# Attention: the second head's operand halves are fetched at the end of the odd job, and the round trip of the row maxima is split into a way out and a way back seven steps later

## The chip, the cores and the metric

One core of one Trainium2 chip runs the whole program. The metric is the device time of one execution in microseconds (us), from the first to the last instruction. The engines are called as in the profile: PE is the matmul engine (TensorE, its weight loads are PEld), DVE is VectorE, ACT is ScalarE, POOL is GpSimd, SP is SyncE. Here SP does no arithmetic: it issues nearly all DMAs of the attention, strictly in the order of its program, and waits on semaphores between them.

## The reference, cut to what matters

A token mixer of four layers, then a causal attention of 16 heads of 64 columns over 2 sequences of 2048 tokens, then a routed feed-forward of 8 experts. All in float32. Only the attention is touched:

```python
T, N_HEAD, HEAD_SIZE = 2048, 16, 64          # B = 2 sequences
latent_kv = x @ w_kv_down
k, v = split(latent_kv @ w_kv_up); q = x @ w_q
att = einsum('bqhd,bkhd->bhqk', q, k) * HEAD_SIZE ** -0.5
att = softmax(where(causal, att, -inf), axis=-1)
y = einsum('bhqk,bkhd->bqhd', att, v).reshape(B, T, HD) @ w_out
h = h + y
```

## The kernel before

**Jobs.** A job is one head of one sequence. 8 pairs of heads times 2 sequences times 2 heads are 32 jobs, g = 0 to 31. Four jobs (`hh` = 0 to 3) form a round of the loop: sequence 0 head 0, sequence 0 head 1, sequence 1 head 0, sequence 1 head 1. An even job is a pair's first head, an odd job its second. A job -1 ahead of the loop prepares job 0.

**Steps.** A job has NS = 40 steps, one for each 128-key tile kc below or on the diagonal of each 512-query block qb: 4 + 8 + 12 + 16. The steps on the diagonal are 512, 384, 256 and 128 columns wide. In its step s PE does, in this order:
- the scores of step s + LAG, LAG = 4 (L1347, L1348, two matmuls into `ps_s`). From step 36 on these are the scores of steps 0 to 3 of the next job, so the last scores of job g are made in step 35;
- what `weave` has put at this step for the **next** job: in odd jobs the projections "proj" of q and k for the next sequence or pair (L1402, L1405), in even jobs values "v" (L1414), and in both the 40 units "max" (L1430: queries times keys, from which DVE takes the row maxima at L1308 and L1312);
- the values of step s (L1359, L1360, L1362, three matmuls into `ps_o`).

**Splits.** Operands are held as a high and a low half. ACT rounds the exponentials of the scores (L1245, L1249), DVE or POOL forms the low half (L1327, L1178), POOL masks the diagonal tiles and rounds the rest (L1191, L1195).

**Placing.** The projections give both heads of a pair at once, into `parts` (ACT L1230 the high, DVE L1291 the low half). In the odd job SP copies the first head's halves of each 512-query block c into `q_both[0]` and `k_both[0]` (`place_first`, four DMAs, L1093 to L1100) and parks the second head's in the DRAM tensor `attention_second` (L1102). In the next, even, job SP fetches them from there into `q_both[1]` and `k_both[1]` (`place_second`, four DMAs for each of four blocks, L1110 to L1114). `placed[c]` counts both. PE waits for it before the first unit "max" of block c (the first units of an even job are at its step 2, those of block 1 at step 5, of an odd job at steps 6 and 9).

**Turning.** When all units of a block are reduced, DVE writes the negated maxima, 128 x 4 numbers (L1320, `max_step`). `turn` writes them to DRAM as one row of 512 (L1122, four bytes at a time), waits until that has landed (L1125, counter `max_out`), and reads the row into a row of `q_both` (L1126, counter `turned`). The scores of block c of the next job wait for `turned[c]` (its block 3 is first used in step 20, by the scores of step 24).

**Order on SP.** SP walks through the same steps: at each the items of `weave`, then the store of an output block at the ends of the blocks (steps 3, 11, 23, 39). By `weave` the maxima of blocks 0 to 3 end in steps 4, 11, 22 and 37 of an even job and in 8, 14, 24 and 37 of an odd one. `place_first` stands at steps 2, 5, 8 and 11 of the odd job, `place_second` four times at step 0 of the even one. The queue of SP is what ties these together: a wait holds all that follows it.

Of the kernel before, what the change touches and what calls it, by code (L numbers as in the profile page):

```python
# [5 lines left out]
P = 128  # L6
F32 = mybir.dt.float32
# [845 lines left out]
def build_attention(nc, d, x_t, c_t, o_t, sums, max_row, second):  # L853
# [19 lines left out]
    HD = P // 2  # L873
    VW = HD + 2
    SCALE = float(HD) ** -0.5
    QB = 512
    NQB, NKC, NQT = T // QB, T // P, T // P
# [4 lines left out]
    NS = len(STEPS)  # L882
# [4 lines left out]
    JOBS = PAIRS * HEADS_PER_ROUND  # L887
    LAG = 4
    S_RING, E_RING, O_RING, M_RING = 2, 5, 2, 4
    DIAGONAL = [kc >= KPQ * qb for qb, kc in STEPS]  # L890
    BELOW = [s for s in range(NS) if not DIAGONAL[s]]
    ACT_ROUNDS = [s for n, s in enumerate(BELOW) if n % 3 != 2]
# [4 lines left out]
    with ExitStack() as ctx:  # L897
# [20 lines left out]
        q_hl, q_hm = [t[:, 0, :] for t in q_both], [t[:, 1, :] for t in q_both]  # L918
# [31 lines left out]
        max_out = [steps(f"at_max_out{c}", 16) for c in range(NQB)]  # L950
        turned = [steps(f"at_turned{c}", 16) for c in range(NQB)]
# [3 lines left out]
        placing_begun = sem("at_placing_begun")  # L955
# [3 lines left out]
        s_full = steps("at_s_full", NS)  # L959
# [45 lines left out]
        def weave(hh, rnd, runs, more):  # L1005

            at = {s: [] for s in range(NS)}
            if not more:
                return at
            after = NP + NP // 2
            if hh % 2 == 1:

                for n in range(NP):
                    at[n + n // 2].append(("proj", n, n // 2 + n % 2 * NQB))
                    at[n + n // 2 + 1].append(("low", n, n // 2))
                for c in range(NQB):  # L1020
                    at[3 * c + 2].append(("place", c, c))
                ready = [3 * c + 6 for c in range(NQB)]
            else:

                at[0] += [("place", c, c) for c in range(NQB)]
                ready = [2 + c for c in range(NQB)]
            if projects_values(hh, rnd, runs):
                for c in range(NQB):
                    at[after + 1 + 2 * c].append(("v", c, c))
                    at[after + 2 + 2 * c].append(("v_split", c, c))  # L1030

            first, last = ready[0], NS - 2
            for n, (i, u) in enumerate(UNITS):
                s = max(first + n * (last - first) // NU, ready[i // KPQ])
                at[s].append(("max", n, (i, u)))
                if i % KPQ == KPQ - 1 and u == i // KPQ:
                    at[s].append(("max_end", u, u))
            return at

        def fills(todo):  # L1040
# [27 lines left out]
        @block.sync  # L1068
        def _(sp):
            def load_qk(pair):  # L1070
                one = bass.ds(pair, 1)
                sp.dma_start(w_q[:], d["w_q"][one].rearrange("a p k n -> (a p) k n")).then_inc(w_qk_in, 16)
                sp.dma_start(w_k[:], d["w_k"][one].rearrange("a p n -> (a p) n")).then_inc(w_qk_in, 16)

            def load_v(pair):
                sp.dma_start(w_v[:], d["w_v"][bass.ds(pair, 1)].rearrange("a p n -> (a p) n")).then_inc(w_v_in, 16)

            def store(g, hh, rnd, qb):
                b, h = hh // 2, hh % 2
                cols = slice(b * T + qb * QB, b * T + (qb + 1) * QB)  # L1080
                i = qb % O_RING
                sp.wait_ge(o_copied.sem, o_copied.done(g, qb + 1))
                sp.dma_start(o_t[bass.ds(rnd * P + h * HD, HD), cols], o_sb[i][0:HD, :]).then_inc(o_stored[i], 16)
                sp.dma_start(sums[bass.ds(rnd * 2 + h, 1), cols], o_sb[i][HD:HD + 1, :]).then_inc(o_stored[i], 16)

            def place_first(g, hh, j, c):

                t, cs = parts[c % 2][:].bitcast(F32), slice(c * QB, (c + 1) * QB)
                own, other = slice(0, HD), slice(HD, P)
                sp.wait_ge(s_full.sem, s_full.done(g - 1))  # L1090
                sp.sem_inc(placing_begun, 1)
                sp.wait_ge(hi_ready.sem, hi_ready.done(j, 2 * c + 1))
                sp.dma_start(q_both[0][own, :, cs].bitcast(F32),  # L1093
                             t[own, Q_HI:Q_HI + 1, :].broadcast_to([HD, 2, QB])).then_inc(placed[c].sem, 16)
                sp.wait_ge(lo_ready.sem, lo_ready.done(j, 2 * c + 1))
                sp.dma_start(q_both[0][other, 0, cs].bitcast(F32), t[own, Q_LO, :]).then_inc(placed[c].sem, 16)
                sp.wait_ge(hi_ready.sem, hi_ready.done(j, 2 * c + 2))
                sp.dma_start(k_both[0][other, 0, cs].bitcast(F32), t[own, K_HI, :]).then_inc(placed[c].sem, 16)
                sp.wait_ge(lo_ready.sem, lo_ready.done(j, 2 * c + 2))
                sp.dma_start(k_both[0][own, :, cs].bitcast(F32), t[own, K_HI:K_LO + 1, :]).then_inc(placed[c].sem, 16)  # L1100
                sp.wait_ge(placed[c].sem, placed[c].done(g))
                sp.dma_start(second[c], t[other, :, :]).then_inc(kept[c].sem, 16)  # L1102

            def place_second(g, hh, j, c):
                t, cs = second[c], slice(c * QB, (c + 1) * QB)
                own, other = slice(HD, P), slice(0, HD)
                sp.wait_ge(s_full.sem, s_full.done(g - 1))
                sp.sem_inc(placing_begun, 1)
                sp.wait_ge(kept[c].sem, kept[c].done(j))
                sp.dma_start(q_both[1][own, :, cs].bitcast(F32),  # L1110
                             t[:, Q_HI:Q_HI + 1, :].broadcast_to([HD, 2, QB])).then_inc(placed[c].sem, 16)
                sp.dma_start(q_both[1][other, 0, cs].bitcast(F32), t[:, Q_LO, :]).then_inc(placed[c].sem, 16)
                sp.dma_start(k_both[1][other, 0, cs].bitcast(F32), t[:, K_HI, :]).then_inc(placed[c].sem, 16)
                sp.dma_start(k_both[1][own, :, cs].bitcast(F32), t[:, K_HI:K_LO + 1, :]).then_inc(placed[c].sem, 16)  # L1114

            def turn(g, hh, c):

                hn, cs = (hh + 1) % 2, slice(c * QB, (c + 1) * QB)
                row = (1 - hn) * HD
                sp.wait_ge(max_step.sem, max_step.done(g + 1, c + 1))  # L1120
                sp.wait_ge(s_full.sem, s_full.done(g - 1))
                sp.dma_start(max_row[0, cs].rearrange("(t p) -> p t", p=P),  # L1122
                             minus_max[:, c * KPQ:(c + 1) * KPQ].bitcast(F32),
                             allow_slow_non_contiguous=True).then_inc(max_out[c].sem, 16)
                sp.wait_ge(max_out[c].sem, max_out[c].done(g + 1))  # L1125
                sp.dma_start(q_hm[hn][row:row + 1, cs].bitcast(F32), max_row[:, cs]).then_inc(turned[c].sem, 16)  # L1126

            def job(g, hh, rnd, more, runs):
                if runs and hh == 1 and more and not isinstance(rnd, int):
                    sp.wait_ge(v_full.sem, v_full.done(rnd * B + 1))  # L1130
                    load_v(rnd + 1)
                if runs and hh == 2 and more and not isinstance(rnd, int):
                    sp.wait_ge(proj_full.sem, proj_full.done(rnd * B + 1))
                    load_qk(rnd + 1)
                todo = weave(hh, rnd, runs, more)
                j = rnd * B + (hh + 1) // 2
                for s in range(NS):
                    for what, n, c in todo[s]:
                        if what == "place" and hh % 2 == 1:
                            place_first(g, hh, j, c)  # L1140
                        elif what == "place":
                            place_second(g, hh, j, c)
                        elif what == "max_end":
                            turn(g, hh, c)
                    if runs and s in ENDS:
                        store(g, hh, rnd, ENDS.index(s))

            for i in range(O_RING):
                sp.sem_inc(o_stored[i], STORES)
            for ev in max_out + turned + placed + kept:  # L1150
                sp.sem_inc(ev.sem, ev.start)
            load_qk(0)
            load_v(0)
            run(sp, job)
            for i in range(O_RING):
                sp.wait_ge(o_stored[i], STORES * (1 + JOBS * NQB // O_RING))
# [1238 lines left out]
```

## Time and profile before

| | us |
|---|---|
| median of 3 runs | 3594.92 (3587.62 to 3598.6) |
| the profiled execution | 3617.44 |
| its span | 3615.7 |
| attention in it | about 949 to 3138 |

| engine | busy us | share of the span |
|---|---|---|
| PE | 3032.0 | 84% |
| DVE | 2389.7 | 66% |
| POOL | 1943.9 | 54% |
| ACT | 1696.7 | 47% |

How to read it: the shares are means over the token mixer, the latent projection, the attention, the router and the experts. The attention takes three fifths of the span. The mean granted clock of PE over the span is 0.924 of 2.4 GHz.

### The profile page before, as it was taken

Reading aid. Unit: us, or ns where it says so; the run is one execution under the profiler, and the core shown is the slowest. Engines: PE = TensorE matmul, PEld = TensorE weight load, DVE = VectorE, ACT = ScalarE, POOL = GpSimd, SP = SyncE. Lnnn points to the kernel's source line nnn. Section 1 sums busy time; section 2 is a strip of 40 time slices with the busy share of each in tenths; the row PEclk is TensorE's granted clock in tenths of the full one; section 3 lists DMA queues with packets and bytes.
Section 4 is the critical chain, followed back from the end, with each engine's and each line's share of the span. In section 5 each row is a group of like instructions: output and inputs, shape, how many; then the busy total and the mean of one; then the engine's idle time right before and its main releaser. Section 6 shows DMA issues by size and latency. Waiting matters only on the chain. (4 is left out here: it accounts for less than half of the span.)

```text
span 3615.7 us, 56778 instructions
## 1 busy us (share of the span) xinstructions
PE 3032.0 (84%) x13750; PEld 2206.6 (61%) x13750; DVE 2389.7 (66%) x4706; ACT 1696.7 (47%) x3266; POOL 1943.9 (54%) x2455
## 2 busy tenths in 40 slices
PE   6999999997677987978978978978988978788387
PEld 4766777775355655656656656656656655466276
DVE  5888888886655656756756756756656656556654
ACT  4556555554244544544544544544544544500154
POOL 4556766565155655655655655655655645700054
PEclk8999999999788999999988988989999988889699
DMA  4000000000424324323323333233233223243144
GB/s 129 18 1 1 30 12 12 1 12 8 113 43 104 68 52 97 68 62 87 68 61 87 69 68 82 67 70 79 67 75 75 67 62 83 82 146 106 57 109 100
DMA packets 201111, 234.80 MB, mean 65 GB/s; under 512 B 93152, under 2 KB 125152, under 8 KB 196448
## 3 DMA queue, kind: packets, MB, share of 16 engines
q1 hardware_dynamic: 182624, 209.03, 23.7%
q0 software_dynamic: 7680, 12.72, 1.8%
q10 hardware_dynamic: 10496, 9.51, 0.8%
q14 instruction: 190, 1.56, 0.4%
q8 instruction: 121, 1.98, 0.3%
HBM read 113.09 MB, written 67.76 MB: 50 GB/s over the span
## 5 line engine op out<-in xcount | busy, mean ns | idle before, releaser
L1245 ACT ACTIVATE at_e<-at_ps_s 128x512 f32<-128x512 f32 (+3 forms) x1280 | 682.9, 535 | 790.3 <-PE at_ps_s L1348 717.2
L1178 POOL TENSOR_TENSOR at_e_lo<-at_e,at_e_hi 128x512 fp32r<-128x512 f32 x512 | 676.4, 1331 | 521.1 <-ACT at_e_hi L1249 495.4
L1430 PE MATMUL at_ps_m<-at_k_both,at_q_both 128*128 128x512 f32 (+3 forms) x1280 | 478.6, 400 | 310.9 <-DMA at_k_both<-attention_second 239.8
L1312 DVE TENSOR_REDUCE at_part_max<-at_ps_m 128x1 f32<-128x512 f32 x768 | 523.5, 686 | 177.4 <-PE at_ps_m L1430 172.0
L1327 DVE TENSOR_TENSOR at_e_lo<-at_e,at_e_hi 128x512 fp32r<-128x512 f32 (+3 forms) x768 | 506.0, 659 | 134.0 <-POOL at_e_hi L1195 131.6
L1308 DVE CUSTOM_DVE_ANT_0 at_ps_m<-at_ps_m,at_mask_qk 128x128 f32<-128x128 f32 (+3 forms) x512 | 253.1, 494 | 430.6 <-PE at_ps_m L1430 428.5
L1195 POOL TENSOR_SCALAR at_e_hi<-at_e 128x512 fp32r<-128x512 f32 (+3 forms) x768 | 439.9, 573 | 149.6 <-POOL at_e L1191 96.9
L1430 PEld LDWEIGHTS at_ps_m<-at_k_both,at_q_both 128*128 128x128 f32 x1280 | 247.4, 198 | 410.6 <-issue 286.5
L1347 PE MATMUL at_ps_s<-at_q_both,at_k_both 128*128 128x512 f32 (+3 forms) x1280 | 483.5, 378 | 14.8 <-ACT at_e_hi L1249 6.4
L1359 PE MATMUL at_ps_o<-at_e_hi,at_v_lo 128*66 128x512 f32 (+3 forms) x1280 | 492.5, 385 | 3.6 <-POOL at_e_hi L1195 3.6
L1348 PE MATMUL at_ps_s<-at_q_both,at_k_both 128*128 128x512 f32 (+3 forms) x1280 | 476.6, 372 | 0.0
L1362 PE MATMUL at_ps_o<-at_e_lo,at_v_hi 128*66 128x512 f32 (+3 forms) x1280 | 469.0, 366 | 1.3 <-DVE at_e_lo L1327 1.0
L1360 PE MATMUL at_ps_o<-at_e_hi,at_v_hi 128*66 128x512 f32 (+3 forms) x1280 | 468.2, 366 | 0.0
L470 DVE SCALAR_TENSOR_TENSOR tm_u<-tm_xin,tm_conv_w,tm_u 128x512 f32<-128x512 f32 x384 | 394.0, 1045 | 59.9 <-ACT tm_xin L350 50.8
L1347 PEld LDWEIGHTS at_ps_s<-at_q_both,at_k_both 128*128 128x128 f32 x1280 | 248.1, 194 | 117.2 <-ACT at_e_hi L1249 11.9
L1191 POOL TENSOR_SCALAR_AFFINE_SELECT at_e<-at_e 128x128 f32<-128x128 f32 x512 | 187.3, 366 | 237.0 <-ACT at_e L1245 170.8
L1249 ACT ACTIVATE at_e_hi<-at_ps_s 128x512 fp32r<-128x512 f32 x512 | 305.0, 596 | 0.0
L1348 PEld LDWEIGHTS at_ps_s<-at_q_both,at_k_both 128*128 128x128 f32 x1280 | 247.9, 194 | 39.7
L1360 PEld LDWEIGHTS at_ps_o<-at_e_hi,at_v_hi 128*66 128x66 f32 x1280 | 179.9, 141 | 104.2 <-issue 21.0
L324 POOL TENSOR_TENSOR tm_u<-tm_u,tm_gate 128x512 f32<-128x512 f32 x128 | 174.0, 1392 | 125.7 <-DVE tm_u L536 125.7
L1362 PEld LDWEIGHTS at_ps_o<-at_e_lo,at_v_hi 128*66 128x66 f32 x1280 | 179.5, 140 | 96.6 <-DVE at_e_lo L1327 5.5
L653 PE MATMUL tm_ring_d<-tm_w_out,tm_u 128*128 128x256 f32 x1024 | 227.2, 379 | 1.6 <-POOL tm_u L324 1.5
(234 smaller groups left out, 5205.5 us busy)
## 6 DMA issues: line engine op xcount, KB each, us to landing
attention_second<-at_parts SPq DMA_DIRECT2D x64, 512.0 KB, 5.4
at_q_both<-at_parts SPq DMA_DIRECT2D x64, 256.0 KB, 3.2
at_k_both<-at_parts SPq DMA_DIRECT2D x64, 256.0 KB, 3.6
at_q_both<-attention_second SPq DMA_DIRECT2D x64, 256.0 KB, 5.2
at_k_both<-attention_second SPq DMA_DIRECT2D x64, 256.0 KB, 5.9
attention_t<-at_o_sb SPq DMA_DIRECT2D x128, 128.0 KB
ro_o_slab<-attention_t SPq DMA_DIRECT2D x8, 2048.0 KB, 10.9
at_q_both<-at_parts SPq DMA_DIRECT2D x64, 128.0 KB, 3.1
```

Source lines behind the costliest of these rows:

```text
L470: dve.scalar_tensor_tensor(out=acc, in0=xin[:, c, j:j + BLK], scalar=conv_w[:, l, c, j:j + 1], in1=acc, op0=ALU.mult, op1=ALU.add).then_in ...
L1178: pool.tensor_tensor(e_lo[sn % E_RING][:, off:], e[sn % E_RING][:, off:], e_hi[sn % E_RING][:, off:].bitcast(F32), ALU.subtract).then_inc( ...
L1195: pool.tensor_scalar(e_hi[sn % E_RING][:, off:], e[sn % E_RING][:, off:], 1.0, 1.0, ALU.mult, ALU.mult).then_inc(e_rounded_pool.sem, 1)
L1245: act.activation(e[sn % E_RING][:, off:], ps_s[sn % S_RING][:, off:], ACT.Exp, scale=SCALE).then_inc(e_ready.sem, 1)
L1312: dve.tensor_reduce(part_max[:, i, u:u + 1], bank[:, 0:w], AX.X, ALU.max).then_inc(max_read.sem, 1)
L1327: dve.tensor_tensor(e_lo[sn % E_RING][:, off:], e[sn % E_RING][:, off:], e_hi[sn % E_RING][:, off:].bitcast(F32), ALU.subtract).then_inc(e ...
L1347: pe.matmul(out[:, off:], k_hh[h][:, keys], q_hl[h][:, queries], start=True, stop=False)
L1348: pe.matmul(out[:, off:], k_lo[h][:, keys], q_hm[h][:, queries], start=False, stop=True).then_inc(s_full.sem, 1)
L1359: pe.matmul(out[:, off:], v_lo[b][:, kc, h, :], e_hi[i][:, off:], start=(kc == 0), stop=False)
L1360: pe.matmul(out[:, off:], v_hi[b][:, kc, h, :], e_hi[i][:, off:], start=False, stop=False)
L1362: pe.matmul(out[:, off:], v_hi[b][:, kc, h, :], e_lo[i][:, off:], start=False, stop=(s in ENDS)).then_inc(pv_done.sem, 1)
L1430: pe.matmul(bank[:, 0:w], q_hl[hn][:, i * P:(i + 1) * P], k_hh[hn][:, u * QB:u * QB + w], start=True, stop=True).then_inc(max_full.sem, 1)
```

## The change

`place_second` moves from step 0 of the even job to step NS - LAG = 36 of the odd job before it, for all four blocks. It waits for the scores of the job that is running (`s_full.done(g)`, made in its step 35) where it waited for those of the job before. `turn` becomes `turn_out` (the write to DRAM, at the step at which the maxima end, as before) and `turn_in` (the wait for that write and the read back), TURN = 7 steps later; block 3, whose maxima end in step 37, is read back at step 6 of the next job. `turn_out` has no wait for scores any more, `turn_in` has one. The number of DMAs and the bytes stay as they are, and no engine but SP has another program.

```diff
+    TURN = 7
@@ weave, odd jobs
                 for c in range(NQB):
                     at[3 * c + 2].append(("place", c, c))
+                    at[NS - LAG].append(("place_second", c, c))
                 ready = [3 * c + 6 for c in range(NQB)]
             else:
-                at[0] += [("place", c, c) for c in range(NQB)]
                 ready = [2 + c for c in range(NQB)]
@@
                     at[s].append(("max_end", u, u))
+                    if s + TURN < NS:
+                        at[s + TURN].append(("turned", u, u))
@@ place_second
-                sp.wait_ge(s_full.sem, s_full.done(g - 1))
+                sp.wait_ge(s_full.sem, s_full.done(g))
@@
-            def turn(g, hh, c):
-                hn, cs = (hh + 1) % 2, slice(c * QB, (c + 1) * QB)
-                row = (1 - hn) * HD
+            def turn_out(g, c):
                 sp.wait_ge(max_step.sem, max_step.done(g + 1, c + 1))
-                sp.wait_ge(s_full.sem, s_full.done(g - 1))
-                sp.dma_start(max_row[0, cs].rearrange("(t p) -> p t", p=P),
+                sp.dma_start(max_row[0, c * QB:(c + 1) * QB].rearrange("(t p) -> p t", p=P),
                              minus_max[:, c * KPQ:(c + 1) * KPQ].bitcast(F32),
                              allow_slow_non_contiguous=True).then_inc(max_out[c].sem, 16)
-                sp.wait_ge(max_out[c].sem, max_out[c].done(g + 1))
-                sp.dma_start(q_hm[hn][row:row + 1, cs].bitcast(F32), max_row[:, cs]).then_inc(turned[c].sem, 16)
+            def turn_in(g, h, c):
+                cs, row = slice(c * QB, (c + 1) * QB), (1 - h) * HD
+                sp.wait_ge(s_full.sem, s_full.done(g - 2))
+                sp.sem_inc(placing_begun, 1)
+                sp.wait_ge(max_out[c].sem, max_out[c].done(g))
+                sp.dma_start(q_hm[h][row:row + 1, cs].bitcast(F32), max_row[:, cs]).then_inc(turned[c].sem, 16)
@@ job on SP
-                        if what == "place" and hh % 2 == 1:
+                        if what == "place":
                             place_first(g, hh, j, c)
-                        elif what == "place":
+                        elif what == "place_second":
                             place_second(g, hh, j, c)
                         elif what == "max_end":
-                            turn(g, hh, c)
+                            turn_out(g, c)
+                        elif what == "turned":
+                            turn_in(g + 1, (hh + 1) % 2, c)
+                    if runs and s == TURN - 1:
+                        turn_in(g, hh % 2, NQB - 1)
```

## Rows read from the trace of the kernel before

**Rows 1.** Busy time by stretch: the whole attention.

```profile
core 0: us, PE busy (x) PEld busy (x) DVE busy (x) ACT busy (x) POOL busy (x), PEclk, DMA share, GB/s
949.00:3138.00 2189.00, 1856.88 (x8576) 1316.91 (x8576) 1362.87 (x2898) 1066.24 (x2113) 1283.04 (x1792) 0.92 0.33 71
```

**Rows 2.** Who waited for whom on PE from 990 to 3138: us, times, longest.

```profile
PE at_ps_m L1430 <- DMA at_k_both<-attention_second: 239.8, 16, 16.7
PE at_ps_m L1430 <- DMA at_k_both<-at_parts: 47.4, 15, 5.3
PE at_ps_m L1430 <- DVE at_parts L1291: 13.8, 15, 2.5
```

**Rows 3.** Timeline of PE, end of job 7 and start of job 8: start, us.

```profile
1534.18 0.27 PE L1348 MATMUL at_ps_s<-at_q_both,at_k_both 128*128 128x128 f32 x1
...
1541.44 0.40 PE L1348 MATMUL at_ps_s<-at_q_both,at_k_both 128*128 128x512 f32 x1
1556.19 0.79 PE L1430 MATMUL at_ps_m<-at_k_both,at_q_both 128*128 128x128 f32 x2 [14.35 <-DMA at_k_both<-attention_second]
...
1561.73 0.39 PE L1430 MATMUL at_ps_m<-at_k_both,at_q_both 128*128 128x512 f32 x1
...
1583.21 0.40 PE L1347 MATMUL at_ps_s<-at_q_both,at_k_both 128*128 128x512 f32 x1
```

**Rows 4.** Timeline of SP's DMA queue over the same stretch.

```profile
1538.54 0.38 SPq L1122 DMA_DIRECT2D attention_max_row<-at_minus_max  x1
1547.50 0.21 SPq L1126 DMA_DIRECT2D at_q_both<-attention_max_row  x1
...
1549.69 0.65 SPq L1110 DMA_DIRECT2D at_q_both<-attention_second  x1
...
1559.61 0.60 SPq L1114 DMA_DIRECT2D at_k_both<-attention_second  x1
...
1561.80 0.41 SPq L1122 DMA_DIRECT2D attention_max_row<-at_minus_max  x1
1572.73 0.23 SPq L1126 DMA_DIRECT2D at_q_both<-attention_max_row  x1
```

**Rows 5.** Landing of L1114: all 64; and L1113, L1114 between 1552.2 and 1554.9.

```profile
DMA to landing us min/median/max: 4.4/5.9/10.4
...
DMA to landing us min/median/max: 4.4/4.7/5.2
```

**Rows 6.** The 7 us after each stop in an even job: two of 16 (columns: Rows 1).

```profile
1019.24:1026.24 7.00, 7.00 (x24) 5.52 (x25) 3.48 (x11) 2.65 (x5) 2.29 (x3) 0.58 1.07 227
...
3047.48:3054.48 7.00, 7.00 (x27) 5.54 (x28) 3.81 (x12) 2.65 (x5) 2.58 (x4) 0.63 1.07 224
```

**Rows 7.** Timelines of SP, DVE and PE at the start of job 9 (odd).

```profile
1615.92 0.21 SPq L1126 DMA_DIRECT2D at_q_both<-attention_max_row  x1
...
1618.34 0.67 SPq L1093 DMA_DIRECT2D at_q_both<-at_parts  x1
...
1612.51 0.69 DVE L1291 TENSOR_TENSOR at_parts<-at_ps_m,at_parts 128x512 fp32r<-128x512 f32 x1 [1.13 <-ACT at_parts L1230]
...
1624.21 0.49 PE L1430 MATMUL at_ps_m<-at_k_both,at_q_both 128*128 128x128 f32 x2 [2.93 <-DMA at_k_both<-at_parts]
```

**Rows 8.** 12 us around each stop in an odd job: two of 15 (columns: Rows 1).

```profile
1084.15:1096.15 12.00, 7.47 (x24) 4.08 (x23) 4.79 (x15) 2.72 (x6) 2.39 (x6) 0.86 0.92 215
...
1619.21:1631.21 12.00, 7.81 (x30) 4.41 (x30) 5.42 (x16) 2.79 (x7) 3.62 (x9) 1.00 0.91 212
```

**Rows 9.** Timeline of DVE: the maxima of block 2 of job 8 are ready.

```profile
1520.77 0.17 DVE L1320 TENSOR_REDUCE at_minus_max<-at_part_max 128x4 fp32r<-128x16 f32 x1
```

**Rows 10.** Timeline of ACT: the output of block 1 of job 8 is copied.

```profile
1569.97 0.59 ACT L1256 ACTIVATE at_o_sb<-at_ps_o 66x512 f32<-66x512 f32 x1
```

**Rows 11.** Timeline of POOL: the rounding of step 8 of job 8.

```profile
1561.73 0.62 POOL L1195 TENSOR_SCALAR at_e_hi<-at_e 128x512 fp32r<-128x512 f32 x1 [0.19 <-POOL at_e L1191]
```

**Rows 12.** Busy time by stretch in job 8 (columns: Rows 1).

```profile
1561.00:1600.00 39.00, 39.00 (x204) 29.62 (x203) 29.13 (x64) 23.81 (x47) 28.10 (x37) 1.00 0.20 36
```

## The prediction

> **What bounds the kernel now.** I read the busy times first. In the attention PE is busy 1856.9 of 2189 us, DVE 1362.9, POOL 1283.0, ACT 1066.2 [rows 1]. Away from the stops below PE is busy 39.00 of 39 us, with POOL at 28.1 and DVE at 29.1 [rows 12]. So PE is the bound, and only its idle time and its clock can be won. The waits of PE come next: 239.8 us in 16 stops, longest 16.7, all at a unit "max" that waits for the operands fetched from `attention_second`; then 47.4 us in 15 stops for operands placed from `parts`, and 13.8 us in 15 for the low halves in `parts` [rows 2]. The stops of the first kind are one in each even job, at its step 2; the others are at steps 6 and 7 of the odd jobs.
>
> Then the timelines, to see who is late. PE ends its last scores of job 7 at 1534.18 + 0.27 = 1534.45, works to 1541.84 and stands until 1556.19 [rows 3]. The two tiles that it waits for have been free since 1534.45. SP could have fetched then, but it issued the write of block 3's maxima at 1538.54, waited until 1547.50 for it to land, did a store, and issued the first fetch at 1549.69 [rows 4]. The stop of 14.35 us is SP's place in its queue, not bandwidth. The odd job's stop is of the same kind: its low half is ready at 1612.51 + 0.69 = 1613.20, SP comes out of the same wait at 1615.92, does its stores and a weight load, places at 1618.34, and PE goes on at 1624.21 after 2.93 us of standing [rows 7].
>
> **Part 1: the fetch at step 36.** It now waits for the scores that end at 1534.45. To SP's reaction I give 0.25 us: from its wake-up to an issue SP needs some tenths where register work lies between, estimated from the gaps of its timeline [rows 4]. The first block is complete 1556.19 - 1549.69 = 6.50 us after its first issue, by PE's own resumption [rows 3, 4]; the 16 stops lie between 6.4 and 7.2. So the data are there at 1534.45 + 0.25 + 6.50 = 1541.20, and PE asks at 1541.84. Over the jobs PE needs 7.06 to 7.44 us from its last scores to the question, so the remainder of a stop is 0 to 0.6 us.
>
> Block 1 is asked for at step 5. Today PE gets there 1561.73 - 1556.19 = 5.54 us after it resumes, a good part of it at half clock; at full clock some 3.1. Its fourth DMA is issued 7 issues of (1559.61 - 1549.69) / 15 = 0.66 us after the first, at 1554.32, and lands 5.2 us later at 1559.5, which is 3.3 us after block 0 [rows 3 to 5]. On the new clock that is 1544.5, and PE is there at 1544.9. Blocks 2 and 3 are asked for at steps 12 and 23, over 10 us on, and the slowest landing of all 64 is 10.4 us [rows 5]. For both blocks together I keep 0.4 us of stop per even job (0 to 1.5): 239.8 - 6.4 = **233.4 us**.
>
> Of what is moved, all 16 issues count: 10.5 us of SP. They now stand ahead of the write of block 3's maxima and of the job's last store; that is priced below.
>
> **Part 2: the clock.** After each of these stops PE runs at half clock, 1.2 GHz, for a while. In the 7 us after the stops the mean granted clock is 0.58 at the first and 0.63 at the last [rows 6], 0.55 to 0.78 over the 16, mean 0.66, with PE busy all the time. Lost are 7 x 0.34 = 2.4 us of work each, 16 x 2.4 = **38 us**, and it goes with the stop: in the stretch with no stop the clock is 1.00 [rows 12]. In the odd jobs the 12 us around the stop show 0.86 at the first and 1.00 in job 9 [rows 8], 0.72 to 1.00 over the 15, mean 0.90: 12 x 0.10 x 15 = 18 us, of which PE was busy for about two thirds: **10 us** (0 to 18).
>
> The Trainium skill, page "TensorE: Matmul & The Clock Gate", section "HAM oscillation — how this bites in real kernels", counts as the price half of the whole throttled time. In this trace most of that time falls into the stop itself, where nothing more is lost: counting the 239.8 us of stops as throttled too would add up to half of them, 120 us, to the gain. That sum is not mine.
>
> **Part 3: the split of the turn.** SP is held about 9 us by each way out (8.96 from 1538.54, 10.93 from 1561.80, right behind the fetches) [rows 4]. With the way back seven steps later it finds the write landed, or nearly. What this gives PE is the odd job's start: SP is free when the low half is ready at 1613.20, so block 0 is placed by about 1613.4 + 3.6 = 1617 where PE asks at 1621.3 [rows 7]; 3.6 us is this placing's usual landing, bounded above by the 5.87 us from 1618.34 to 1624.21. ACT, which waited for `parts` to be copied out, is served 4 us earlier too, and with it the stops of 13.8 us. I leave 0.2 us per odd job: 47.4 + 13.8 - 3.2 = **58.0 us**. In job -1 the placing of block 3 no longer stands behind the turn of block 0; this may save 0 to 5 us of the preparation, taken as **2**.
>
> **Part 4: what is late next.** Three things are moved back or behind.
> - The write of block 3's maxima. SP ends its fetches at 1534.7 + 10.5 = 1545.2 and writes then instead of at 1538.5. Behind the fetches a way out took 10.93 us [rows 4]: 1556.2. The way back has no landing of its own in the trace; I bound it by 2 and 9 us, the latter a way out. So the row is there between 1558 and 1565. It is first used in step 20. PE reached that at 1583.21 [rows 3], 27.0 us after the stop, or 24.6 at full clock: 1566.4. Hidden, by 1 to 8 us.
> - The last store of the odd job, at about 1546 behind 3 MB of fetches. ACT must wait for it before it overwrites the same buffer at step 11: 1569.97 [rows 10], 13.8 us after the stop, 11.4 at full clock, so 1553.2. Landings of 4.4 to 10.4 us [rows 5] put the store's at 1550.4 to 1556.4. ACT may stand 0 to 3 us; PE needs its next result some 2 us later. I take 0.3 us per even job: **-5 us**.
> - Today POOL, ACT and DVE catch up while PE stands. POOL finished the rounding of step 8 at 1562.35 [rows 11], PE used it some 3 us later. Without the stop POOL starts the block with two splits unfinished; counted through its operations it keeps about 1 us of lead. Cost 0 (0 to 1 us per even job); with the cover gone it is PE that waits.
>
> **The sum.** 233.4 + 38 + 10 + 58.0 + 2 - 5 = 336.4 us off the profiled execution's 3617.4 gives 3281. That execution lies 22.5 us above the median of the runs, so the forecast for the median is **3258 us**.
>
> **The rivals.**
> 1. *Completions behind the burst.* If a small DMA behind the fetches reports only when they are done, store and turn of block 3 come some 3 us later than I set. For it: the 10.93 us against 8.96. Against: those 2 us are the whole difference seen. Then ACT stands 3 to 5 us at step 11 and PE 2 to 3 of them: 16 x 2.5 = 40 us, **3298**. The Trainium skill, page "DMA: Bandwidth & Descriptors", section "Queues, rings and completion order", says it: the semaphore write of a DMA lands only after every earlier write of the same DMA engine. By that rule store and maxima wait for the whole burst; the trace agrees in direction with the 10.93 us.
> 2. *A helper engine becomes the bound* in steps 3 to 12 of even jobs, where DVE and POOL have near as much work as PE. 1 to 3 us per even job, taken at 2: **3290**. For it: the lead shrinks. Against: POOL at 72% in the stretch that includes these steps, with PE not waiting [rows 12].
> 3. *The fetch does not start at step 36,* because SP still stands in the way back of block 2. Its maxima are ready at 1520.77 [rows 9], a way out makes it 1529.8, and the fetch may start at 1534.5: 4.7 us of slack. If SP reached that write 10 us late as it does now, each stop would keep some 5 us: 16 x 5 = 80, **3338**.
> 4. *Slower than before.* The moved fetches hold back the write of block 3's maxima, and step 20 of the even job waits for the row. It costs 16 us for each us beyond the 1 to 8 us of cover; to eat 336 us it would need the row 21 us after PE, a round trip above 30 us where the longest way out shows 10.93 [rows 4]. **3600** and up.
>
> **How the numbers follow.** Chances: my forecast 0.78, rival 1 0.09, rival 2 0.07, rival 3 0.04, rival 4 0.02. The forecast's own spread: down 6 + 5 + 8 + 3 us with no remainders and the upper clock and preparation terms, to 3236; up, with 1 us more in each even job and no odd clock gain, to 3285, and the 22.5 us between execution and median may itself be partly stops: to 3305. The range takes in rivals 1 and 2: **3235 to 3325**. A measurement of this kernel can tell 0.3%, 11 us, from no change. Faster 0.97, within 0.3% 0.01, slower 0.02.
>
> **What would show it.** The waits of PE should have no entry for `attention_second` above some 10 us, and the fetches should be issued within 0.5 us of the last scores. The granted clock in the attention should rise from 0.92 to near 1.00, even jobs should be some 17 us shorter (239.8 / 16 and the 2.4 us of clock), odd ones 4 to 5 us (58 + 10 over 15). SP's wait for `max_out` should fall to a small part. A stop at step 20 for the maxima's row speaks for rival 4, one of ACT at L1256 for a store for rival 1, stops of PE for POOL or DVE in steps 3 to 12 of even jobs for rival 2. I am wrong if even jobs shorten by less than 13 us.

## The result, and the profile after

The changed kernel takes 3364.6 us (median of 4 runs, 3359.9 to 3370.4) where the kernel before takes 3595.2: ratio 0.9362, 95% interval 0.934 to 0.9384. It is faster by 6.4%, as forecast in sign, but the range of 3235 to 3325 us ends 40 us below it, and the forecast was 107 us too low.

The page's first parts, and busy time by stretch for the attention (answers to [rows 1]):

```profile
span 3360.3 us, 56799 instructions
PE 3001.3 (89%) x13750; PEld 2179.4 (65%) x13750; DVE 2407.4 (72%) x4706; ACT 1694.7 (50%) x3266; POOL 1961.0 (58%) x2455
...
947.00:2880.00 1933.00, 1827.58 (x8575) 1289.99 (x8575) 1379.63 (x2899) 1063.96 (x2112) 1297.35 (x1792) 0.98 0.40 81
```

The attention went from 2189 to 1933 us, the whole gain. PE's granted clock in it rose from 0.92 to 0.98. The profiled execution took 3362.0 us, 2.6 us below its median.

Who waited for whom, on PE from 947 to 2880 and then on ACT from 990 to 2900 (answers to [rows 2]; L1440 was L1430, L1357 was L1347, L1301 was L1291):

```profile
PE at_ps_s L1357 <- ACT at_e L1255: 41.1, 21, 3.9
PE at_ps_m L1440 <- DVE at_parts L1301: 18.9, 19, 2.5
PE at_ps_s L1357 <- ACT at_e_hi L1259: 10.6, 30, 0.8
PE at_ps_m L1440 <- DMA at_k_both<-at_parts: 6.8, 6, 2.5
...
PE at_ps_m L1440 <- DMA at_k_both<-attention_second: 4.4, 2, 4.1
...
ACT at_o_sb L1266 <- DMA attention_sums<-at_o_sb: 56.2, 14, 5.7
ACT at_parts L1240 <- DMA attention_second<-at_parts: 54.2, 15, 5.4
```

The 239.8 us for the fetches fell to 4.4. In their place PE waits 41.1 us for exponentials of ACT, 28.6 of them at step 14 of even jobs, and ACT waits 56.2 us, 14 times, for a store's small second DMA. One such place in full, job 8: SP's queue, then ACT, then PE (answers to [rows 3, 4, 10]):

```profile
1464.79 0.65 SPq L1113 DMA_DIRECT2D at_q_both<-attention_second  x1
...
1475.54 0.60 SPq L1117 DMA_DIRECT2D at_k_both<-attention_second  x1
1476.25 0.54 SPq L1122 DMA_DIRECT2D attention_max_row<-at_minus_max  x1
1476.99 0.55 SPq L1086 DMA_DIRECT2D attention_t<-at_o_sb  x1
1477.72 0.29 SPq L1087 DMA_DIRECT2D attention_sums<-at_o_sb  x1
...
1488.35 1.91 SPq L1132 DMA_DIRECT2D at_q_both<-attention_max_row  x2
...
1489.29 0.59 ACT L1266 ACTIVATE at_o_sb<-at_ps_o 66x512 f32<-66x512 f32 x1 [4.99 <-DMA attention_sums<-at_o_sb]
...
1490.42 0.79 PE L1357 MATMUL at_ps_s<-at_q_both,at_k_both 128*128 128x512 f32 x1 [2.95 <-ACT at_e L1255]
```

The fetches start 0.2 us after the last scores (1464.60), as forecast. The row of maxima follows, then the last store of the odd job. That store, issued at 1477.72, lands 11.6 us later. ACT stands 4.99 us for its buffer at step 11, PE 2.95 us at step 14, and the matmul that ends PE's stop lasts 0.79 us and not 0.39. The clock fell with the stop: the granted clock is 0.50, the level of 1.2 GHz, from 1490.4 to 1492.0, and 1.00 from 1494 to 1504. The question for the experiments was what makes this store late: the 3 MB of fetches ahead of it, or the row of maxima between them.

### The profile page after: what moved, and what is told of

It reads as the page before. It is cut to its first block and busy times, and to the rows that moved or that the text cites. A ratio compares the mean times of both kernels' runs of the same rounds, so it can differ in the third digit from the quotient of the medians.

```text
span 3360.3 us, 56799 instructions
## 1 busy us (share of the span) xinstructions
PE 3001.3 (89%) x13750; PEld 2179.4 (65%) x13750; DVE 2407.4 (72%) x4706; ACT 1694.7 (50%) x3266; POOL 1961.0 (58%) x2455
## 5 line engine op out<-in xcount | busy, mean ns | idle before, releaser
L1337 DVE TENSOR_TENSOR at_e_lo<-at_e,at_e_hi 128x512 fp32r<-128x512 f32 (+3 forms) x768 | 531.9, 693 | 188.8 <-POOL at_e_hi L1205 159.0
L1357 PE MATMUL at_ps_s<-at_q_both,at_k_both 128*128 128x512 f32 (+3 forms) x1280 | 479.9, 375 | 53.4 <-ACT at_e L1255 41.1
L1440 PE MATMUL at_ps_m<-at_k_both,at_q_both 128*128 128x512 f32 (+3 forms) x1280 | 469.3, 392 | 39.2 <-DVE at_parts L1301 18.9
L1369 PE MATMUL at_ps_o<-at_e_hi,at_v_lo 128*66 128x512 f32 (+3 forms) x1280 | 485.5, 379 | 3.4 <-POOL at_e_hi L1205 2.4
L1357 PEld LDWEIGHTS at_ps_s<-at_q_both,at_k_both 128*128 128x128 f32 x1280 | 242.6, 190 | 168.9 <-ACT at_e L1255 58.9
L1440 PEld LDWEIGHTS at_ps_m<-at_k_both,at_q_both 128*128 128x128 f32 x1280 | 241.3, 191 | 128.9 <-DVE at_parts L1301 43.7
L1201 POOL TENSOR_SCALAR_AFFINE_SELECT at_e<-at_e 128x128 f32<-128x128 f32 x512 | 196.8, 384 | 191.2 <-ACT at_e L1255 135.5
L1358 PEld LDWEIGHTS at_ps_s<-at_q_both,at_k_both 128*128 128x128 f32 x1280 | 243.0, 190 | 37.2
L1370 PEld LDWEIGHTS at_ps_o<-at_e_hi,at_v_hi 128*66 128x66 f32 x1280 | 175.7, 137 | 102.8 <-issue 19.8
```

The costliest lines, as they stand in the source:

```text
L1337: dve.tensor_tensor(e_lo[sn % E_RING][:, off:], e[sn % E_RING][:, off:], e_hi[sn % E_RING][:, off:].bitcast(F32), ALU.subtract).then_inc(e ...
L1357: pe.matmul(out[:, off:], k_hh[h][:, keys], q_hl[h][:, queries], start=True, stop=False)
L1358: pe.matmul(out[:, off:], k_lo[h][:, keys], q_hm[h][:, queries], start=False, stop=True).then_inc(s_full.sem, 1)
L1369: pe.matmul(out[:, off:], v_lo[b][:, kc, h, :], e_hi[i][:, off:], start=(kc == 0), stop=False)
L1370: pe.matmul(out[:, off:], v_hi[b][:, kc, h, :], e_hi[i][:, off:], start=False, stop=False)
L1440: pe.matmul(bank[:, 0:w], q_hl[hn][:, i * P:(i + 1) * P], k_hh[hn][:, u * QB:u * QB + w], start=True, stop=True).then_inc(max_full.sem, 1)
```

## The experiments

All ratios are to the kernel before, timed on the same chip in the same rounds. It took 3594 to 3598 us in the first three sets and 3634 in the last.

**The two halves of the change, each alone.** `e1_turn_only` takes the fetch back to its old place:

```diff
-                    at[NS - LAG].append(("place_second", c, c))
             else:
+                at[0] += [("place_second", c, c) for c in range(NQB)]
@@ place_second
-                sp.wait_ge(s_full.sem, s_full.done(g))
+                sp.wait_ge(s_full.sem, s_full.done(g - 1))
```

> The changed kernel with the fetch of the second head's halves put back to step 0 of the even job; only the turn stays split. Theory A (SP's place in its queue made the old stops; in the changed kernel the store that stands behind the fetches is late and holds ACT): SP is no longer held for 9 us by the way out, so the fetch starts right after the last store, about 5 us before the old place; the stop at step 2 falls from 15 to about 5 us, 16 x 5 = 80 us of stops remain, with some half-clock time behind each; the odd jobs keep their gain; ACT no longer waits at the copy of block 1, because the store goes ahead of the fetches. Median 3360 to 3395 us. Theory B (a helper engine, POOL or DVE, is the new bound of the even job, and the store plays no part): the stop of 5 us comes on top of what the changed kernel loses, 3430 to 3470 us.

`e2_fetch_only` is the kernel before with the early fetch; `turn` stays in one piece:

```diff
+                    at[NS - LAG].append(("place_second", c, c))
             else:
-                at[0] += [("place", c, c) for c in range(NQB)]
@@ place_second
-                sp.wait_ge(s_full.sem, s_full.done(g - 1))
+                sp.wait_ge(s_full.sem, s_full.done(g))
```

> The kernel before with the early fetch alone; the turn is the old one, which holds SP until its write has landed. Theory A: the way out of block 3 stands behind the fetches, and the last store of the odd job behind its wait, some 12 us later than in the changed kernel; ACT waits for that store at the copy of block 1 for about 10 us and PE for most of it, 16 x 9 = 144 us of stops at step 13 or 14 of the even jobs; the odd jobs keep their old stop at step 6. Median 3460 to 3520 us. Theory B (the store plays no part): only the odd jobs' part of the gain is missing, 3400 to 3430 us.

Measured: e1 3503.9 us (ratio 0.974, 0.9716 to 0.9763), e2 3434.1 (0.9551, 0.9527 to 0.9575). Neither is where theory A had it: e1 is 109 us above, e2 26 us below, and both are above what theory B said. By the medians the fetch alone brings 163.5 us, the split alone 93.7, both 230.5. Each miss shows something. The timeline of SP in e1, and PE where it goes on:

```profile
1504.14 0.38 SPq L1121 DMA_DIRECT2D attention_max_row<-at_minus_max  x1
...
1507.38 0.65 SPq L1112 DMA_DIRECT2D at_q_both<-attention_second  x1
1508.08 2.50 SPq L1114 DMA_DIRECT2D at_q_both<-attention_second  x1
1510.62 0.60 SPq L1115 DMA_DIRECT2D at_k_both<-attention_second  x1
...
1517.44 0.79 PE L1439 MATMUL at_ps_m<-at_k_both,at_q_both 128*128 128x128 f32 x2 [10.06 <-DMA at_k_both<-attention_second]
```

SP no longer waits for the row's landing, but the second fetch behind it takes 2.50 us to issue where 0.60 is usual, and PE gets its first block 10.06 us after the first issue, not 6.5. The long issue is only part of this: 9 of the 256 fetch issues in e1 take over 1 us, and the fourth DMA of a block lands after 9.1 us (median) in e1 and 5.9 in the kernel before. In e2 it is the other way round: SP has waited for the row to land before it issues the same store. SP and ACT in e2:

```profile
1491.86 0.65 SPq L1109 DMA_DIRECT2D at_q_both<-attention_second  x1
...
1515.05 0.28 SPq L1083 DMA_DIRECT2D attention_sums<-at_o_sb  x1
...
1516.99 0.59 ACT L1255 ACTIVATE at_o_sb<-at_ps_o 66x512 f32<-66x512 f32 x1 [4.28 <-DMA attention_sums<-at_o_sb]
```

The store lands in 1.9 us, where it took 11.6 in the changed kernel. (This alone does not tell the row from the fetches, because both were done when e2 issued the store.) It is issued 23.2 us after the first fetch, not 12.9, and yet ACT waits only a little more (69.9 us in all against 56.2): what SP loses by waiting for the row, the store gains by running without it.

**Taking the store off ACT's path.** `e3_four_out`, four output buffers and counters:

```diff
-        o_sb = [sb(f"at_o_sb{i}", [VW, QB]) for i in range(O_RING)]
+        o_sb = [sb(f"at_o_sb{i}", [VW, QB]) for i in range(NQB)]
-                        act.wait_ge(o_stored[qb % O_RING], (g * (NQB // O_RING) + qb // O_RING + 1) * STORES)
+                        act.wait_ge(o_stored[qb], (g + 1) * STORES)
```

> The changed kernel with four output buffers in SBUF, each with its own counter, where two were used by turns, so that the copy of block 1 waits for a store of one job ago and not for the last one. Theory A: ACT's 56 us of waiting at the copy go, and with them the stops of PE at steps 13 to 15 with their half-clock time: 40 to 70 us less than the changed kernel's 3364, so 3295 to 3325 us. Theory B (POOL or DVE is the bound there): ACT's wait goes and PE waits for another engine, 3350 to 3365 us.

`e4_two_and_two`, half of the fetches at the old place:

```diff
-                    at[NS - LAG].append(("place_second", c, c))
+                    if c < 2:
+                        at[NS - LAG].append(("place_second", c, c))
             else:
+                at[0] += [("place_rest", c, c) for c in range(2, NQB)]
```

> The changed kernel with only blocks 0 and 1 fetched at step 36 of the odd job; blocks 2 and 3, which PE asks for at steps 12 and 23, are fetched at step 0 of the even job as before the change. The way out of block 3 and the last store then stand behind half of the fetches. Theory A: the store is issued some 5 us earlier and behind half the bytes, ACT's wait goes, 3295 to 3325 us, as with four buffers. If the fetches of blocks 2 and 3 were late, PE would stop at step 12 for a DMA. Theory B: as the changed kernel, 3350 to 3365 us.

Measured: e3 3328.9 us (0.9247, 0.9218 to 0.9277), 36 us less than the changed kernel and 4 above what was expected; POOL and DVE are not what PE waited for at step 14. So taking the late store off ACT's path is worth 36 us. e4 3390.9 (0.943, 0.9407 to 0.9452), 26 us **more**. ACT's wait for the store is gone there too, but PE now stops at step 5 for block 1. Landings of the fetch's fourth DMA, as far as the traces tell them (blocks 0 to 2 in the changed kernel, 1 and 2 in e4): in the changed kernel, in e4, then block 1 of job 8 in the changed kernel and in e4, where its issue is 0.7 us ahead of the row's write:

```profile
DMA to landing us min/median/max: 4.2/5.4/7.1
...
DMA to landing us min/median/max: 5.0/10.0/12.4
...
DMA to landing us min/median/max: 6.3/6.3/6.3
...
DMA to landing us min/median/max: 11.2/11.2/11.2
```

The two medians are not of the same DMAs: the blocks told for the changed kernel all stand well ahead of the row's write, those of e4 right ahead of it and right behind. The last two lines are of the same block behind the same fetches, and only in e4 is the row's write next to it: 11.2 us for 6.3. That speaks for the row's write, and against the bytes.

**Bytes, order or pieces.** Three edits of the changed kernel. `e5_quarter_bytes`:

```diff
-                t, cs = second[c], slice(c * QB, (c + 1) * QB)
+                t, cs = second[c][:, :, 0:N], slice(c * QB, c * QB + N)
@@ with N = P in the running jobs, QB in job -1
```

> The changed kernel with the same 16 fetches a pair at the same places, but each only of the first 128 of its 512 columns (save in the job ahead of the loop), so a quarter of the bytes; the rest of the operands stays as an earlier job left it. The runs so far show the last store landing 9 to 12 us after its issue, and fetches landing after 10 us (median) when the row of maxima is written just behind them, against 5.4 us. Theory A1 (the bytes of the fetches hold up what stands behind them): the store lands in 5 to 6 us, ACT's wait at the copy of block 1 and the stops of PE behind it go, 3315 to 3340 us. Theory A2 (it is the write of the row of maxima, 512 pieces of 4 bytes, issued just ahead of the store, that holds it up): ACT still waits for the store, most of the 40 us stay, 3350 to 3365 us.

This kernel leaves out three quarters of each fetch, so its output differs from the reference; only its time is used.

`e6_store_first`:

```diff
-                        elif what == "max_end":
+                        elif what == "max_end" and c < NQB - 1:
                             turn_out(g, c)
@@ after the last step
+                if more:
+                    turn_out(g, NQB - 1)
```

> The changed kernel with the way out of block 3's maxima issued after the last store of the job and not before it; all fetches stay ahead of both. Theory A2 (the row's write holds up the store behind it): ACT's wait at the copy falls from 56 to under 15 us, the stops of PE at steps 13 to 15 go, 3320 to 3340 us. Theory A1 (the bytes of the fetches do): the store is issued 0.7 us earlier, and nothing else changes, 3355 to 3365 us.

`e7_wide_row`:

```diff
-                sp.dma_start(max_row[0, c * QB:(c + 1) * QB].rearrange("(t p) -> p t", p=P),
+                sp.dma_start(max_row[0, c * QB:(c + 1) * QB].rearrange("(p t) -> p t", p=P),
```

> The changed kernel with the row of maxima written as 128 pieces of 16 bytes (each partition's four numbers side by side) and not as 512 pieces of 4 bytes. The numbers then stand in another order in the row, so the shift of a query is that of another one. Same DMAs, same places, same bytes. Theory A2: way out and store land sooner, the store within 6 to 8 us, and the stops go, 3315 to 3340 us; SP's waits for the way out, 588 us in the changed kernel, fall to less than half. Theory A1: SP's waits may shrink, but the store still waits for the fetches, 3350 to 3365 us.

| kernel | median us | ratio (95%) | ACT's wait for the store |
|---|---|---|---|
| changed | 3364.6 | 0.9362 (0.934 to 0.9384) | 56.2 |
| e5, a quarter of the bytes | 3339.2 | 0.9295 (0.9276 to 0.9315) | 39.2 |
| e6, store ahead of the row | 3318.3 | 0.9235 (0.921 to 0.926) | 26.0 |
| e7, row in 128 pieces | 3269.5 | 0.9093 (0.9077 to 0.911) | 0.3 |

With the same fetches ahead of it, and in the same order, the store is in time once the row has 128 pieces and not 512. The bytes count for a part (e5 lies within what theory A1 said, at its upper edge, but keeps two thirds of ACT's wait). Two expectations were missed: in e6 ACT still waits 26.0 us where theory A2 had under 15, so being ahead of the row does not fully protect the store, and e7 lies 45 us below the range of theory A2. ACT's and SP's waits in e7:

```profile
  DMA attention_sums<-at_o_sb: 0.3, 1
...
SPq L1132 <- DMA attention_max_row<-at_minus_max: 96.2, 67, 3.7
```

SP's wait for the way out was this in the changed kernel:

```profile
SPq L1132 <- DMA attention_max_row<-at_minus_max: 587.6, 95, 9.7
```

e7 brought 95 us, where taking the store off ACT's path (e3) had brought 36. From the first scores of a job to those of the next, even jobs take 57.2 us on average in the changed kernel, 55.2 in e3 and 52.6 in e7, odd jobs 61.6, 61.8 and 60.4. So some 60 us of the 95 came by other ways than this store. In the odd jobs PE's and ACT's waits for `parts` went. SP shows why, here at the start of job 9 in the changed kernel and then in e7:

```profile
1528.67 0.39 SPq L1122 DMA_DIRECT2D attention_max_row<-at_minus_max  x1
...
1532.09 2.53 SPq L1096 DMA_DIRECT2D at_q_both<-at_parts  x1
1534.66 4.80 SPq L1099 DMA_DIRECT2D at_q_both<-at_parts  x1
...
1506.14 0.67 SPq L1096 DMA_DIRECT2D at_q_both<-at_parts  x1
1506.87 0.59 SPq L1099 DMA_DIRECT2D at_q_both<-at_parts  x1
```

SP no longer waits for the row, but it places block 0 of the odd job 3.4 us behind the row's write, and there the issues themselves take up to 4.8 us. From the first of them to the copy to `attention_second` it is 6.5 us on average in the changed kernel and 3.4 in e7. The part in the even jobs beside the store was not followed in this way. Its order of the numbers is not usable in general, because a query is shifted by another query's maximum.

The burst of fetches does delay what is issued behind it. Landings in e7 of job 8's last fetch (issued at 1456.78), of the row's write right behind it (1457.49), and of a row's write at the end of job 6, with no burst ahead (1389.75):

```profile
DMA to landing us min/median/max: 6.6/6.6/6.6
...
DMA to landing us min/median/max: 6.1/6.1/6.1
...
DMA to landing us min/median/max: 1.4/1.4/1.4
```

The small write lands 0.2 us after the burst. Without it the same write took 1.4 us, and 2.3 at the end of job 8 (1502.73). ACT copies block 1 only at 1465.44, so this costs nothing here. In the changed kernel the longer row was what the store landed with: SP found the row's write landed at 1488.35, and ACT found the store landed at 1489.29.

**A version with the right order.** `e8_turned_on_dve`:

```diff
-                            dve.tensor_reduce(minus_max[:, ts], part_max[:, ts, :], AX.X, ALU.max,
-                                              negate=True).then_inc(max_step.sem, 1)
+                            dve.tensor_reduce(minus_max[:, c, 0:KPQ], part_max[:, ts, :], AX.X, ALU.max,
+                                              negate=True).then_inc(max_neg.sem, 1)
+                            dve.wait_ge(max_neg.sem, max_neg.done(g + 1, c + 1))
+                            dve.transpose(max_t[:, c, :], minus_max[:, c, :].bitcast(F32)).then_inc(max_step.sem, 1)
@@ turn_out
+                for k in range(P // 32):
+                    sp.dma_start(max_row[0, c * QB:(c + 1) * QB].rearrange("(t k j) -> k t j", t=KPQ, j=32)[k],
+                                 max_t[32 * k:32 * k + KPQ, c, :]).then_inc(max_out[c].sem, 16)
```

> The changed kernel, computing the same, with the maxima turned on DVE: each block's 128 x 4 negated maxima are transposed in 32 x 32 squares (one more DVE instruction a block, 128 in all) and then written to the DRAM row as 16 pieces of 128 bytes (four small DMAs) and not as 512 of 4 bytes; the order in the row is the right one. Theory A2 (the 512 small pieces of the row's write hold up the DMAs around them, and SP): as the kernel with 128 pieces of 16 bytes or better, 3262 to 3285 us, no waits of ACT for a store, SP's waits for the way out under 100 us. Rival (that kernel gained from the other order of the numbers in the row, not from the pieces): 3330 to 3365 us.

Measured: 3268.0 us (0.9086, 0.9065 to 0.9107), as expected. It computes what the reference asks and beats both kernels, the changed one by 97 us. Its transposes and SP's wait:

```profile
L1338 DVE STREAM_TRANSPOSE at_max_t<-at_minus_max x128: 211/212/215, 966.0 to 2739.1; 128x32 f32<-128x32 f32 x128
...
SPq L1135 <- DMA attention_max_row<-at_max_t: 38.2, 48, 1.7
```

**The cheap row in the other kernels.** The one-line edit of e7 in the kernel before (`e9`), in e1 (`e10`) and in e4 (`e11`); in all three a query's shift is another one's.

> The kernel before with the row of maxima written as 128 pieces of 16 bytes (the shift of a query is then that of another one); nothing of the change. Theory A2: a way out takes about 3 us and not 9, so SP begins the fetch at step 0 some 6 us sooner and is not late in the odd jobs: the even jobs' stop falls from 14.4 to about 8 us (16 x 6 = 96 us), the odd jobs' stops of 52 us go: 3430 to 3460 us. Then the change is worth some 170 us on top of a cheap row, and a good part of what it gains against the kernel before is this row's price. Theory A1: the way out is short of nothing but its landing, and the stops stay: 3570 to 3600 us.

> The kernel with only the turn split and the fetches at step 0 of the even job, with the row written as 128 pieces of 16 bytes. With 512 pieces it took 3504 us where 3360 to 3395 had been expected: the row's write was issued just ahead of the fetches, SP then stood 2 to 3 us at a DMA issue, and the first block landed 2 us later than elsewhere. Theory A2: with the cheap row the fetch starts about 5.5 us after the last scores, one issue takes 0.6 us again, and the stop is 5 us as first expected: 3350 to 3385 us. Rival (fetches at step 0 are slow there for another reason): 3440 us and more.

> The kernel with blocks 0 and 1 fetched at step 36 and blocks 2 and 3 at step 0 of the even job, with the row of maxima written as 128 pieces of 16 bytes. With 512 pieces it took 3391 us where 3295 to 3325 had been expected: block 1, whose last fetch is issued 0.7 us ahead of the row's write, landed after 11 us, and PE stopped at step 5 of the even jobs for it (45 us in all). If the row's pieces slow also the DMAs issued ahead of them and still in flight, the cheap row ends this: no stop at step 5, 3262 to 3290 us. If block 1 was late for another reason (the store or the later fetches behind it), the stops at step 5 stay, 3310 us and more.

Measured: e9 3423.3 us (0.9514, 0.9492 to 0.9536), 7 us under what was expected; e10 3399.9 (0.945, 0.9429 to 0.9472), 15 over; e11 3267.3 (0.8996, 0.8973 to 0.9019, on the chip where the kernel before takes 3634). In e9 a way out takes 3.0 us:

```profile
1482.94 0.34 SPq L1122 DMA_DIRECT2D attention_max_row<-at_minus_max  x1
1485.94 0.21 SPq L1126 DMA_DIRECT2D at_q_both<-attention_max_row  x1
```

In e10 the fetch starts 7.3 us after the last scores and not the 5.5 that I had set, no fetch issue takes over 0.7 us, and PE stops 102.8 us in all where e1 stopped 170.5. In e11 the landings (all 64), that of block 1 of job 8, and PE's waits for the fetches are:

```profile
DMA to landing us min/median/max: 4.2/5.3/6.7
...
DMA to landing us min/median/max: 5.8/5.8/5.8
...
  PE at_ps_m L1444: 1.7, 4
```

against 11.2 us for that block and 44.9 us of waits in e4. So the row's pieces also slow what was issued just ahead of them.

**The starting point.** `before_again` is the kernel before, profiled once more:

> The kernel before, profiled once more. Its first profiled execution took 3617 us, 22 us over its median, while each of the four runs above has its profiled execution within 0.3% of its median. If that execution held some 20 us of stops of its own, this one takes 3590 to 3605 us and the sum of my terms starts too high by the difference. If profiling costs the kernel before 20 us as a rule, it shows 3610 to 3625 again.

It took 3595.7 us. Its waits on PE:

```profile
PE at_ps_m L1430 <- DMA at_k_both<-attention_second: 230.4, 16, 16.3
...
PE at_ps_m L1430 <- DMA at_k_both<-at_parts: 37.5, 15, 4.3
...
PE at_ps_m L1430 <- DVE at_parts L1291: 16.9, 22, 3.1
```

That is 284.8 us of stops, where [rows 2] have 301.0. Of the 22 us by which the first profiled execution was longer, 16 lay in the very stops that I took off.

## Why the prediction was wrong

- **What bounds the kernel:** right. PE was the bound, and its stops and its clock were what could be won.
- **Part 1, the fetch at step 36:** right. First issue 0.2 us after the last scores, waits for the fetches down from 239.8 to 4.4 us (6.4 were left to them).
- **Part 2, the clock:** right in kind, too large for this kernel. The granted clock is 0.98 in the attention, and PE's busy time there, for the same matmuls, fell by 29 us (1856.9 to 1827.6), where 48 had been set for the clock. In e7, without the new stops, it fell by 57, to 1799.7.
- **Part 3, the split:** half right. SP was in time for the odd jobs' operands: PE's wait for them fell from 47.4 to 4.3 us from 990 us on. But the 13.8 us for the low halves did not go (15.5 over the same stretch). I had put them to ACT's wait for the copy to `attention_second`. That wait did not end (54.2 us are left), because the placing that now comes early has its DMAs issued beside the row's write, where an issue took up to 4.80 us. It is absent in e7, and PE's wait is 2.5 us there. Nor did SP find the write landed seven steps later: its waits for the way out, forecast to fall to a small part, fell from 1093.3 us to 587.6.
- **Part 4, the last store: this is the step that failed.** I set its landing at 4.4 to 10.4 us, from fetches beside which no row was being written, and took 5 us in all. It landed after 9 to 12 us with the row's write just ahead of it. By e3 this alone cost 36 us and not 5. The text priced the way out only as a wait of SP. The old `turn` kept SP from issuing anything else while 512 pieces of 4 bytes were written; the split let other DMAs run beside them, and several then paid. With the row in 128 pieces the changed kernel takes 3269.5 us, within 12 us of the forecast. So the price of the row's 512 pieces while other DMAs are in flight, for which the sum had no term, is 95 of the 107 us missed: 36 by way of the store, the rest by other ways, of which the slow issues at the start of the odd jobs are seen in the traces. That the remainder is as small as 12 us is partly luck, because the next point alone moved the forecast by more.
- **The offset:** I took off 22.5 us for the profiled execution's distance to the median, after I had taken off the stops that held 16 of them. That counts them twice. The changed kernel's profiled execution lies 2.6 us below its median, so nothing of the 22.5 us was left to take off; in e7 other terms came out somewhat better than set and hide part of this.
- **Rival 1** had the right place (ACT at L1266, then PE near step 13) and a price of 40 us against the 36 of e3, but named the wrong transfer. What it says of the burst is so: in e7 the row's write lands 0.2 us after the last fetch, 6.1 us after its issue and not 1.4 or 2.3. That is in time for ACT, whose wait is 0.3 us. The wait of 56.2 us needs the row of 512 pieces, which stands between burst and store. The Trainium skill's rule ("DMA: Bandwidth & Descriptors", "Queues, rings and completion order") holds for every earlier write of the same DMA engine, and so for the row's write as well as for the fetches; the traces agree with it for both, the store being found landed 0.9 us after the row in the changed kernel. The rule does not cover e4, where DMAs ahead of the row are late too.
- **Rival 2** (POOL, DVE) fell: e3 and e7 leave them their work, and the stops at step 14 go. **Rivals 3 and 4** did not occur: at the fetch SP came early and waited for PE's last scores, 15 times and 63.1 us in all (rival 3 also read SP's lateness at block 2 as 10 us, where the write stands at 1526.89, 6.1 us after the maxima), and the row of block 3 came back at 1488.35, over 10 us ahead of step 20.
- My own mark, even jobs shorter by at least 13 us, was missed: from first scores to first scores they went from 69.85 to 57.24 us on average, by 12.6. Odd jobs went from 65.35 to 61.64, by 3.7. In e7 both are what had been forecast for the changed kernel (17 us, and 4 to 5): 52.61 and 60.36, 17.2 and 5.0 less.

Left open: whether the pieces cost at the DMA engines or in DRAM; whether it is their number or their size of 4 bytes, since the row always has 2 KB and one falls as the other rises; and how much of e5's 25 us is bytes and how much is the overlap in time with the row.

## What to carry to other kernels

A wait that holds a queue may also be what keeps a costly transfer alone. Before it is split, ask what will then run beside that transfer, ahead of it as well as behind. Ask into how many pieces a DMA falls, and how small they are, before you count its bytes: 2 KB in 512 pieces of 4 bytes cost this kernel 173 us before the change and 95 after it, and 128 DVE transposes of 0.21 us took nearly all of that away.

## What the runs showed of the hardware that was not expected

- SP went on 8.96 us after it issued a DRAM write of 2 KB in 512 pieces of 4 bytes with no burst ahead (kernel before, 1538.54), and 3.0 us after it issued one in 128 pieces of 16 bytes (e9).
- The same small store lands after 11.6 us behind fetches and such a row, after 1.9 us with both done (e2).
- A small write right behind a burst of fetches lands with the burst: 6.1 us after its issue, and 1.4 or 2.3 us with no burst ahead (e7).
- A fetch issued 0.7 us **ahead** of such a row landed after 11.2 us (e4). The same block landed after 6.3 us with no row beside it (changed kernel) and after 5.8 us with the cheap row (e11).
- A DMA issue on SP behind such a row took 2.50 us (e1) and 4.80 us (changed kernel) instead of 0.60. The row is not the only cause of long issues: one in the kernel before took 2.08 us at 1496.51, with no row being written.
- The Trainium skill ("DMA: Bandwidth & Descriptors", "Specifications") says that line rate needs transfers of 512 bytes, and that below them the DMA engine reads, modifies and writes. Here pieces of 4, 16 and 128 bytes are all below it, and only those of 4 bytes, of which there are most, were dear: 3364.6 us against 3269.5 (e7) and 3268.0 (e8).
